# A vision tower block on eight cores: one instruction block in place of two, and a reordered front

### Which function is being tuned?

```python
def _L0_tok_ref(log_dt, Lambda, W, L):              # W is the input x: H=128, N=64, L=1024
    dt_Lambda = dt[:, None, 0] * Lambda[None, :, 0] + 1j * (dt[:, None, 1] * Lambda[None, :, 1])
    P_max = jax.lax.stop_gradient(dt_Lambda * (gt0 * (L - 1)))
    dt_Lambda_neg = dt_Lambda * (1 - 2 * gt0)
    num = jnp.exp(dt_Lambda_neg) - 1
    den = jnp.exp(dt_Lambda_neg * L) - 1
    Wc = Wc * num * _reciprocal(den * Lam, EPS)
    P = dt_Lambda[..., None] * pos - P_max[..., None]
    K = jnp.einsum('chn,hnl->chl', Wc, jnp.exp(P))
    return K.real.astype(jnp.float32)
...
    W_q = jnp.sum(alphas * bases.astype(x.dtype), axis=0)      # _L0_ffn_ref, K=4 bases of 1024x1024
    return jnp.einsum('bsi,oi->bso', x, W_q)
...
    h = _L0_tok_ref(L0_tok_log_dt, L0_tok_Lambda, x, 1024)
    h = jnp.concatenate([jnp.broadcast_to(cls_tok, (h.shape[0], 1, h.shape[2])), h], axis=1)
    h = h + _L0_attn_ref(_layernorm(h, axis=-1), L0_attn_wq, L0_attn_wk, L0_attn_wv, L0_attn_wo)
    h = h + _L0_ffn_ref(_layernorm(h, axis=-1), L0_ffn_bases, L0_ffn_alphas)
    return h
```

### What does the change do?

- Both parts are put in one block; what the meeting between them ensured is now ensured by semaphore waits (for `cv`, `kp`, the memsets of `pr`, the first statistics, the low part of panel 2).
- GpSimd computes the phases of A ahead of the picks (the operands of the weight chunks). The magnitudes are multiplied into A1 and A2 in quarters: A1 on VectorE and A2 on GpSimd, the first quarter ahead of the steps, the others ahead of steps 1, 4 and 7. Before, GpSimd did both, whole, ahead of the steps.
- VectorE rounds the phases of C through two PSUM tiles and squares `lam` early. ScalarE takes A's absolute value and first sine earlier among its weight copies.
- In the steps: weight chunks 6 and 7 follow steps 2 and 5 (before: 0 and 2), the panels are loaded after steps 0 and 1 (before: 2 and 6), turned rows and their high parts have steps of their own, w1 is copied after step 5 and w0 after step 9, and VectorE subtracts the low part of w1 ahead of step 9. GpSimd subtracts that of w0 behind the steps (before: VectorE w0, GpSimd w1).
- The low parts of the last turned rows come after the transformer's first statistics.

```diff
--- before.py
+++ after.py
@@ -99,7 +99,7 @@
...
-def prelude(nc, mem, io):
+def prelude(nc, mem, io, block, scope):
@@ -108,17 +108,22 @@
...
     START = (0, 2 * QUARTER - 1, 3 * QUARTER - 1)
-    SQUARE, NORM, TURN_ROWS, HIGH, RSTD = 1, 2, 4, 5, 5
-    LOW_AFTER = 9
+    SQUARE, NORM, RSTD = 1, 2, 5
+    TURN_AFTER = (8, 11, STEPS - 1)
+    HIGH_AFTER = (8, 12, STEPS - 1)
+    LOW_AFTER = 11
     after = lambda i, lag: [t for t, first in enumerate(START) if min(first + lag, STEPS - 1) == i]
     before = lambda i, lag: [t for t, first in enumerate(START) if min(first + lag, STEPS) == i]
-    PANEL_AFTER = (2, 6)
-    SPLIT_AFTER = (6, 10)
-    CHUNK_AFTER = {0: LATE, 2: LATE + 1}
-    STORE_AFTER = 3
+    PANEL_AFTER = (0, 1)
+    SPLIT_AFTER = (9, 5)
+    SECOND_LOW_AFTER = 9
+    CHUNK_AFTER = {2: LATE, 5: LATE + 1}
+    STORE_AFTER = {1: 2, 6: 3}
+    ROWS_AFTER = {4: 0, 9: 1, 12: 2}
+    A_QUARTERS = {1: 1, 4: 2, 7: 3}
     with ExitStack() as ctx:
         sb = lambda n, s, d=F32: ctx.enter_context(nc.sbuf_tensor(n, s, d))
-        sem = lambda n: ctx.enter_context(nc.semaphore(n))
+        sem = lambda n: scope.enter_context(nc.semaphore(n))
         NE = ND + NC + NA
@@ -227,7 +232,8 @@
...
         scaled = sem("p_scaled")
-        a_scaled = sem("p_a_scaled")
+        a1_scaled = sem("p_a1_scaled")
+        a2_scaled = sem("p_a2_scaled")
         chain = sem("p_vector_chain")
@@ -250,7 +256,8 @@
...
         low_ready = sem("p_low_ready")
-        block = ctx.enter_context(nc.Block())
+        p1_low = sem("p_second_panel_low")
+        mem["tokens_multiplied"], mem["tokens_evicted"], mem["early_low"], mem["rows_turned"] = multiplied, evicted, low_ready, turned
@@ -311,7 +318,6 @@
...
             sp.dma_start(mem["xc"][:], io["cls"].partition_broadcast(P)).then_inc(mem["xc_loaded"], 16)
-            store_weights(2)
@@ -328,10 +334,10 @@
...
                 sp.dma_start(dst, xk[i % XK].rearrange("r (q p) -> r q p", p=NBT)).then_inc(tok_stored[i % XK], 16)
-                if i == STORE_AFTER:
-                    store_weights(3)
-                if i % QUARTER == 0 and i > 0:
-                    load_quarter(i // QUARTER - 1)
+                if i in STORE_AFTER:
+                    store_weights(STORE_AFTER[i])
+                if i in ROWS_AFTER:
+                    load_quarter(ROWS_AFTER[i])
                 if i in PANEL_AFTER:
@@ -361,16 +367,15 @@
...
+            pool.wait_ge(turns_ready, 1)
+            G_.tensor_tensor(grid(A2, NA), *outer(turns[:], "A"), ALU.mult).then_inc(a_phase, 1)
+
+            pool.wait_ge(a_round, 1)
+            G_.tensor_tensor(A2, A2, whole[:, 0:SZ["A"]], ALU.subtract).then_inc(a_reduced, 1)
             pool.wait_ge(parts_ready, 1)
...
             make_pick(range(2, CHUNKS))
-            pool.wait_ge(turns_ready, 1)
-            G_.tensor_tensor(grid(A2, NA), *outer(turns[:], "A"), ALU.mult).then_inc(a_phase, 1)
             load_bases(NBASE)
-            pool.wait_ge(a_round, 1)
-            G_.tensor_tensor(A2, A2, whole[:, 0:SZ["A"]], ALU.subtract).then_inc(a_reduced, 1)
             load_bases(NBASE + 1)
@@ -380,11 +385,14 @@
...
             G_.tensor_tensor(D2, D2, mpart("D"), ALU.mult).then_inc(scaled, 1)
-            for t in range(2):
-                pool.wait_ge(a_sin, t + 1)
-                G_.tensor_tensor((A1[:], A2)[t], (A1[:], A2)[t], mpart("A"), ALU.mult).then_inc(a_scaled, 1)
+
+            def scale_a2(quarter):
+                v = a_cut(A2, quarter)
+                G_.tensor_tensor(v, v, a_cut(mpart("A"), quarter), ALU.mult).then_inc(a2_scaled, 1)
+
+            pool.wait_ge(a_sin, 2)
+            scale_a2(0)
             pool.wait_ge(scaled, 3)
-            pool.wait_ge(a_scaled, 2)
@@ -396,16 +404,21 @@
...
                 norm_parts(i)
+                if i in A_QUARTERS:
+                    scale_a2(A_QUARTERS[i])
                 need(pool, multiplied, i - DEEP + 1)
+                if i % (STEPS // A_CUTS) == 0:
+                    pool.wait_ge(a2_scaled, i // (STEPS // A_CUTS) + 1)
                 G_.tensor_tensor(b_view(B2[i % DEEP]), *b_product(C2, D2, i), ALU.mult).then_inc(b2_ready, 1)
...
             pool.wait_ge(mem["split_high"], 2)
-            G_.tensor_tensor(mem["w1"][:, 1].rearrange("p i n -> p (i n)"), mem["stage"][1][:],
-                             mem["w1"][:, 0].rearrange("p i n -> p (i n)").bitcast(F32),
-                             ALU.subtract).then_inc(mem["split_low"], 1)
+            pool.wait_ge(p1_low, 1)
+            G_.tensor_tensor(mem["w0"][:, 1].rearrange("p i n -> p (i n)"), mem["stage"][0][:],
+                             mem["w0"][:, 0].rearrange("p i n -> p (i n)").bitcast(F32),
+                             ALU.subtract).then_inc(mem["split_low"], 2)
@@ -445,6 +458,8 @@
...
             nc.scalar.activation(D1a[:], D2, ACT.Abs).then_inc(d_abs, 1)
+            act.wait_ge(a_reduced, 1)
+            nc.scalar.activation(A1[:], A2, ACT.Abs).then_inc(a_abs, 1)
             copy_weights(0)
@@ -454,17 +469,19 @@
...
             copy_weights(1)
-            act.wait_ge(a_reduced, 1)
-            nc.scalar.activation(A1[:], A2, ACT.Abs).then_inc(a_abs, 1)
             act.wait_ge(a_abs, 1)
+            nc.scalar.activation(A1[:], A1[:], ACT.Sin, scale=-TURN, bias=signs[:, 6:7]).then_inc(a_sin, 1)
             copy_weights(2)
-            nc.scalar.activation(A1[:], A1[:], ACT.Sin, scale=-TURN, bias=signs[:, 6:7]).then_inc(a_sin, 1)
-            copy_weights(3)
             nc.scalar.activation(A2, A2, ACT.Sin, scale=TURN).then_inc(a_sin, 1)
-            for n in range(4, LATE):
+            for n in range(3, LATE):
                 copy_weights(n)
-            n_var = [0]
+            def high_parts(t):
+                for half in range(2):
+                    act.wait_ge(turned, 2 * t + half + 1)
+                    high, _, source = tile_parts(t, half)
+                    nc.scalar.activation(high, source, ACT.Copy).then_inc(high_ready, 1)
+
             for i in range(STEPS):
@@ -472,6 +489,8 @@
...
                     copy_weights(CHUNK_AFTER[i])
+                if i in HIGH_AFTER[:2]:
+                    high_parts(HIGH_AFTER.index(i))
                 for t in after(i, 0):
@@ -500,19 +519,16 @@
...
                                          bias=bias[r]).then_inc(rows_ready, 1)
-                for t in after(i, HIGH):
-                    for half in range(2):
-                        act.wait_ge(turned, 2 * t + half + 1)
-                        high, _, source = tile_parts(t, half)
-                        nc.scalar.activation(high, source, ACT.Copy).then_inc(high_ready, 1)
                 if i in SPLIT_AFTER:
...
                         act.wait_ge(scaled, 3)
-                        act.wait_ge(a_scaled, 2)
+                        act.wait_ge(a1_scaled, A_CUTS)
+                        act.wait_ge(a2_scaled, A_CUTS)
                     nc.scalar.activation(mem[f"w{k}"][:, 0].rearrange("p i n -> p (i n)"), mem["stage"][k][:],
                                          ACT.Copy).then_inc(mem["split_high"], 1)
+            high_parts(2)
@@ -542,10 +558,13 @@
...
             turns_p = pG[:, 0:H]
+            V.tensor_tensor(lam2[:, 0:1], lam[:, 0:1], lam[:, 0:1], ALU.mult)
+            V.tensor_tensor(lam2[:, 1:2], lam[:, 1:2], lam[:, 1:2], ALU.mult)
             link(V.tensor_scalar(turns_p, a[:, 1, :], 1.0 / TWO_PI, None, ALU.mult))
-            k_d, k_y, k_c = whole[:, 2048:3072], whole[:, 3072:3584], whole[:, 3584:4608]
-            k_a = whole[:, 0:SZ["A"]]
+            V.tensor_tensor(lam2[:, 0:1], lam2[:, 0:1], lam2[:, 1:2], ALU.add)
+
+            k_d, k_y = whole[:, 2048:3072], whole[:, 3072:3584]
             link(V.tensor_tensor(grid(pD[:], ND), *outer(turns_p, "D"), ALU.mult))
@@ -555,6 +574,8 @@
...
             last.then_inc(parts_ready, 1)
+            dve.wait_ge(a_phase, 1)
+            V.tensor_scalar(whole[:, 0:SZ["A"]], A2, MAGIC, MAGIC, ALU.add, ALU.subtract).then_inc(a_round, 1)
             link(V.tensor_scalar(k_d, pD[:], MAGIC, MAGIC, ALU.add, ALU.subtract))
@@ -567,21 +588,18 @@
...
             link(V.tensor_tensor(grid(f_c, NC), *outer(turns_p, "C"), ALU.mult))
-            link(V.tensor_scalar(k_c, f_c, MAGIC, MAGIC, ALU.add, ALU.subtract))
-            link(V.tensor_tensor(f_c, f_c, k_c, ALU.subtract))
+            halves = [f_c[:, 512 * k:512 * k + 512] for k in range(2)]
+            V.tensor_scalar(pU[:], halves[0], MAGIC, MAGIC, ALU.add, ALU.subtract)
+            link(V.tensor_scalar(pG[:], halves[1], MAGIC, MAGIC, ALU.add, ALU.subtract))
+            V.tensor_tensor(halves[0], halves[0], pU[:], ALU.subtract)
+            link(V.tensor_tensor(halves[1], halves[1], pG[:], ALU.subtract))
             for k, t in enumerate((C1, C2)):
                 V.scalar_tensor_tensor(t[:], f_c, signs[:, 4 + k:5 + k], f_c, ALU.mult, ALU.max).then_inc(c_phase, 1)
-            dve.wait_ge(a_phase, 1)
```

(54 more changed lines are left out.)

### What did one profiled run look like?

One profiled execution on the slowest core, in us unless ns is written; L12 is line 12 of the kernel. 1 busy time (PEld: TensorE's weight loads), 2 busy tenths in 40 slices (PEclk: granted clock), 3 DMA queues, 4 the chain that ended last, 5 costly groups with the idle time before them and its releaser, 6 DMA issues.

```text
span 355.8 us, 7645 instructions; the slowest of 8 cores (350.5 to 355.8 us)
## 1 busy us (share of the span) xinstructions
PE 281.1 (79%) x3084; PEld 250.5 (70%) x3084; DVE 219.3 (62%) x365; ACT 165.0 (46%) x446; POOL 156.2 (44%) x112
## 2 busy tenths in 40 slices
PE   0244509747499999999985889988898499989996
PEld 0244509736399998888863588775877489889996
DVE  0999938896972376539689285593968653841111
ACT  1878614559415022234589286674867622230000
POOL 2468998979510029559797500010010500914000
PEclk9975656998769999999999699998999889999999
DMA  6933981795460295200333300000000120411111
GB/s 175 356 123 125 373 321 26 258 262 140 138 252 0 97 325 189 101 0 2 119 118 120 111 10 3 0 2 0 2 2 2 15 105 0 135 46 46 46 44 46
DMA packets 17203, 37.66 MB, mean 106 GB/s; under 512 B 9840, under 2 KB 12432, under 8 KB 13840
## 3 DMA queue, kind: packets, MB, share of 16 engines
q1 hardware_dynamic: 15872, 28.76, 25.2%
q0 software_dynamic: 1152, 8.39, 6.8%
q10 hardware_dynamic: 144, 0.02, 0.0%
HBM read 24.57 MB, written 8.40 MB: 93 GB/s over the span
## 4 chain that ended last, share of the span: by engine, by line
PE 53%; DVE 10%; issue 4%; POOL 3%; ACT 2%; DVEq 0%; POOLq 0%; ACTq 0%
PE pI L1251 26%; PE pT L1251 12%; PE pS L1340 3%; DVE pr L1193 3%; PE pS L1251 3%; PE pO L1368 3%; PE pT L1351 2%; DVE tl L1181 2%; DVE xn L1138 2%; POOL wsum L1016 2%; DVE ecls L1203 1%; PE pT L1282 1%; PE pI L1313 1%; DVE x L1236 1%; DVE ob L1209 1%
## 5 line engine op out<-in xcount | busy, mean ns | idle before, releaser
L1086 ACT ACTIVATE pr<-pr,top 128x128 f32<-128x128 f32 x128 | 49.5, 392 | 9.2 <-DVE top L1197 9.2
L669 PE MATMUL pW<-pick,base 128*128 128x32 bf16 x768 | 21.4, 184 | 28.6 <-POOL pick L361 15.2
L669 PEld LDWEIGHTS pW<-pick,base 128*128 128x128 bf16 x768 | 20.7, 101 | 29.2 <-POOL pick L361 15.2
L1251 PE MATMUL pI<-w,th 128*128 128x256 f32 x176 | 34.8, 297 | 2.9 <-DVE x L1236 2.9
L1038 POOL TENSOR_TENSOR rs<-rs,rope 128x512 f32<-128x512 f32 x10 | 20.7, 2074 | 36.7 <-DVE KT L1153 27.1
L690 PE MATMUL pW<-work 128*64 128x64 f32 x512 | 21.2, 244 | 18.4 <-DVE work L649 9.9
L1236 DVE TENSOR_TENSOR x<-pI,x 128x256 f32<-128x256 f32 x36 | 14.8, 411 | 30.5 <-PE pI L1251 30.4
L1098 ACT ACTIVATE pt<-pT 128x512 f32<-128x512 f32 x32 | 18.9, 590 | 31.6 <-PE pT L1351 31.5
L690 PEld LDWEIGHTS pW<-work 128*64 128x64 f32 x512 | 19.3, 157 | 19.8 <-issue 14.7
L1193 DVE TENSOR_TENSOR pr<-pS,mask 128x512 f32<-128x512 f32 x32 | 21.8, 682 | 16.9 <-PE pS L1340 16.9
L1251 PE MATMUL pI<-wh,th 128*128 128x256 f32 x84 | 25.5, 304 | 8.4 <-DVE tl L1181 6.6
(11 more groups left out here) (236 smaller groups left out, 867.3 us busy)
## 6 DMA issues: line engine op xcount, KB each, us to landing
stage<-in_panels SPq DMA_DIRECT2D x10, 1024.0 KB, 6.2
base<-in_bases POOLq DMA_DIRECT2D x8, 1024.0 KB, 9.9
wf<-wfs SPq DMA_DIRECT2D x4, 1024.0 KB, 8.1
stage<-wf SPq DMA_DIRECT2D x4, 1024.0 KB, 4.8
x<-x_tok SPq DMA_DIRECT2D x4, 512.0 KB, 9.3
out_tokens<-x SPq DMA_DIRECT2D x16, 128.0 KB, 1.9
x_tok<-xk SPq DMA_DIRECT2D x10, 128.0 KB, 3.0
wfs<-x_tok SPq DMA_DIRECT2D x2, 512.0 KB, 5.3
```

Source lines behind the costliest of these rows:

```text
L669: last = nc.tensor.matmul(pW[n % 2 if n < LATE else 1][:, i, OB * b:OB * (b + 1)], base[n % NBASE][:, b, P * i:P * (i + 1)], pick[:, NPART ...
L1086: last = nc.scalar.activation(v, v, ACT.Exp, scale=-1.0, bias=top[par][:, 4 * j + m:4 * j + m + 1], accum_out=sums[par][:, 4 * j + m:4 * j ...
L1251: last = nc.tensor.matmul(out, lhs(a, i), rhs(b, i), start=(i == blocks.start and k == 0), stop=(i == blocks.stop - 1 and k == 2))
```

### How fast was the old version?

| what | value |
|---|---|
| time, median of 3 runs | 357.05 us (356.7 to 358.35) |
| profiled execution: its own time | 357.62 us |
| profiled execution: span of the slowest core, of all cores | 355.8 us, 350.5 to 355.8 us |
| mean granted TensorE clock of the cores | 0.903 to 0.913 |
| busy: TensorE (PE) | 281.1 us, 79% |
| busy: VectorE (DVE) | 219.3 us, 62% |
| busy: ScalarE (ACT) | 165.0 us, 46% |
| busy: GpSimd (POOL) | 156.2 us, 44% |
| one token step on VectorE: L645, L646, L649 | 0.70, 0.68, 0.69 us |
| one token step on GpSimd: L401, L402 | 1.07, 1.05 us |
| 20 to 30 us: PE, DVE, ACT, POOL busy; granted clock | 3.11, 9.89, 7.70, 5.12 us; 0.59 |
| 50 to 60 us | 6.27, 6.61, 1.97, 8.78 us; 0.53 |
| 70 to 80 us | 4.71, 9.26, 5.66, 7.44 us; 0.99 |
| 92 to 98 us | 1.94, 5.67, 1.38, 2.05 us; 0.78 |
| 122 to 150 us (28 us) | 28.00, 16.22, 5.76, 15.03 us; 1.00 |

### What happened to the run time?

Faster: a run takes 1.6% less time than it did.

The changed kernel takes 351.62 us (median of 4 runs, 351.4 to 352.26), the kernel before 357.58 us (median of 4, 356.7 to 358.35). The ratio is 0.9837, 95% interval 0.9807 to 0.9867: faster by 6.0 us. Where ratios are given, executions in which the cores of one die were slower at a lower granted clock (one of the run with A's phases behind the picks, one of the run with the loads apart and the last quarter on GpSimd, and two of the kernel before beside it) are left out. The profiled execution has a span of 349.7 us on its slowest core (343.5 to 349.7 over the cores), and a mean granted clock of 0.921 to 0.946 where it was 0.903 to 0.913.

The account below looks back on a forecast made before the run. GpSimd and VectorE were taken to bound the front and token steps, TensorE nearly all the waits from 97.71 us on. 8.5 - 5.5 + 3.7 = 6.7 us gained, so 350.4 us, range 346.0 to 355.5.

Parts of the forecast that it names:

- The first token matmul 8.5 us earlier: Front: most of GpSimd's 9.0 us scaling of A1 and A2 leaves the stretch before the steps; 8.5 us off.
- A's earlier phases on GpSimd: Front: GpSimd's subtraction of A, which held a VectorE operation 4.44 us, comes earlier; counted within the 8.5 us.
- VectorE's small chain: Front: VectorE operations held 4.44 us behind GpSimd's subtraction of A were to start some 4 us earlier.
- the later picks: Front: operands of the weight chunks come later; no size of its own, named as a way to a slower time.
- The steps 5.5 us longer: Token steps: deferred work returns, with no slack beside 2.07 us of VectorE work per step; loop grows about 5.5 us.
- VectorE's quarters: Token steps: VectorE gets three quarters of A1's scaling, 0.6 us each.
- w1's low part: Token steps: VectorE's subtraction for the second panel, about 2.1 us without GpSimd in its way.
- mutual blocking: Token steps: VectorE and GpSimd delay each other on operands in SBUF, about 1.5 us added.
- The end 3.7 us shorter: Behind the steps: class products wait about 4.7 us, for GpSimd's 4.55 us subtraction, instead of 8.4 us; 3.7 us less.
- Nothing counted for the clock: Class products: 24 matmuls ran 5.46 us at a low clock; no gain was counted for it.
- The strongest way to the other side: Steps: SBUF blocking in most steps, stalled evictions, late weight chunks; loop grows some 15 us, giving 360 us; slower 0.06.
- The row load that was issued a step later: Token steps: it would stall evictions; part of the slower case of some 15 us, no size of its own.

### Why the prediction came out right, and which of its terms were off

**What made the kernel faster.** The main cause is that the magnitudes of A are multiplied in by quarters, of which one stands ahead of the token steps. With A scaled whole on GpSimd again and everything else as changed, the kernel took 0.9958 of the time before instead of 0.9837: 4.3 of the 6.0 us were gone, and from the exponential of `dt` to the first token matmul it took 46.20 us instead of 39.15. The second cause is the end. With the two blocks, both low parts of the panels behind the steps, and the low parts of the last rows ahead of the meeting, it took 0.9896: 2.1 us gone, though the intervals of the two ratios still touch (0.9859 to 0.9934 against 0.9807 to 0.9867). The two undone separately account for 6.4 us, the gain of 6.0 within the intervals. What the single block alone gives was not measured.

**The first token matmul 8.5 us earlier.** It came 6.7 us earlier, counted from the exponential of `dt` (45.86 to 39.15 us, medians of the cores). The mechanism was right: GpSimd's 9.0 us of scaling, of which 1.26 us are left. The size was too large, and the term that failed is the order. The prediction counted A's earlier phases on GpSimd as a help, and VectorE's small chain as free some 4 us earlier. They are no help: with the quarters undone and the phases early, the front was as long as before (46.20 against 45.86 us), and with the phases late and the quarters kept, the first token matmul came 2.5 us earlier still (36.63 us). Two things were pushed back. VectorE's small chain moved its wait and kept most of it: an operation of 0.16 us was held 3.46 us behind GpSimd's product of A at the start, on all eight cores, and VectorE had no gap from there to its first sum, for which the first token matmul waited on six cores. And the picks came later, and with them TensorE's weight chunks, which now end within 1 us of the first token matmul on all cores. The prediction named the later picks and gave them no price of their own.

**The steps 5.5 us longer.** They grew by 4.6 us (37.99 to 42.60). The sum was near, its parts were not. The prediction took 1.8 us for VectorE's quarters, 2.1 us for w1's low part and 1.5 us for mutual blocking. The quarters as a whole cost 1.5 us in the steps (with A scaled whole they took 41.05 us), the end's part, w1's low part on VectorE, 1.9 us (with the end as before they took 40.69 us); the other 1.2 us were not isolated. What was mis-seen is the form of the blocking. It is no small surcharge on each operation but one long wait: the last quarter of A1, 0.7 us of work, took 2.9 to 7.0 us on seven of the eight cores. GpSimd ran its products back to back, and VectorE's multiplication, both of whose operands lie in SBUF, came in once GpSimd paused, on six of the seven; on the seventh (2.9 us) GpSimd's gap was under 0.1 us. GpSimd paused when it was three steps ahead of TensorE, which itself waited for VectorE. The Trainium skill, "SBUF — State Buffer", section "SBUF: two separate sides", states that a VectorE operation with two SBUF inputs and a GpSimd operation that reads SBUF take the shared port pair as an exclusive lock, for a whole instruction, whichever starts first. The trace agrees that they exclude each other, and shows more: on one core VectorE's multiplication was passed over at four boundaries between GpSimd operations in a row. It is not always so: the quarter ahead of step 4 took 0.88 to 0.90 us on all eight cores, coming in at the first boundary. What decides it is not shown. VectorE's products with an operand in PSUM took 0.67 to 0.70 us beside the same GpSimd products.

Taking this wait away did not shorten the steps. With the quarter moved to GpSimd they took 42.47 us, with the panel loads put apart 43.66, and with both 45.28, where w1's low part took 7.6 us on every core. What shortened them, besides scaling A whole, was w1's low part behind the steps: to 40.69 us with the end as before, though the quarter was still held 5 us on six cores, and to 40.96 us with the quarter on GpSimd besides. VectorE's part of the steps fell from 40.7 us to 38.9 and 38.2 us in these two runs, and to 37.4 us with the loads apart as well, still 2 us above the 35.5 of before. GpSimd's added work is the likely floor of these 2 us (four pieces of 1.27 us in the steps, and on the fastest core it never paused for over 1.2 us), but no run took it away. The other wait in this stretch is ScalarE's for the store of a token tile, 3.6 to 5.0 us on four cores of the changed kernel and about 1.7 and 5.7 us on a fifth. It came of the two panel loads of 1 MB that now follow each other on the queue: with them apart it was gone. Neither wait has a price of its own: with the one gone, the other took its place.

**The end 3.7 us shorter.** From GpSimd's panel half to the first class product it was 8.38 us and is 4.65 us: 3.7 us, as predicted. The class products wait for GpSimd's 4.55 us and nothing else. From the last token matmul it is 6.20 to 3.68 us, since TensorE used to finish later behind GpSimd's start than it does now.

**Nothing counted for the clock.** Behind the first class product the kernel gained 1.2 us (257.2 to 256.0 us, medians of the cores, which spread over 254.7 to 258.4 us), for which the prediction had no term. The clock of the class products is one part that can be seen. Before, the time from the first class product to the first turned rows was 4.6 to 5.3 us on all eight cores; now it is 2.8 to 3.0 us on four of them and 4.2 to 5.3 us on the others. Stretches of core 2, before and then after (busy time and instruction count of PE, PEld, DVE, ACT, POOL; granted clock; DMA share; GB/s); the class products start at 94.69 and at 88.78 us:

```profile
85.00:95.00 10.00, 4.75 (x61) 4.15 (x57) 9.16 (x8) 5.21 (x12) 5.23 (x4) 0.56 0.52 144
95.00:105.00 10.00, 10.00 (x68) 10.00 (x68) 5.99 (x14) 1.79 (x4) 1.10 (x2) 0.76 0.60 224
```

```profile
85.00:95.00 10.00, 7.40 (x65) 7.11 (x63) 5.84 (x13) 3.47 (x7) 4.89 (x5) 1.00 0.68 208
```

The granted clock was 0.56 and 0.76 around the class products before, and is 1.00 after. TensorE had paused 3.70 us ahead of them on this core before, and 1.88 us after. The shorter pause alone does not explain it: core 4 of the changed kernel paused 1.87 us and still ran its class products at the lower clock.

```profile
91.45:96.90 5.45, 5.45 (x25) 5.45 (x26) 2.82 (x7) 0.00 (x0) 0.72 (x3) 0.50 0.74 203
```

Nor does the clock of the class products explain all of the 1.2 us. With the end as before put back alone, the rest behind the first class product was 257.2 us again instead of 256.0, and the stretch to the first turned rows 4.1 to 5.3 us. But with the quarter on GpSimd and w1's low part behind the steps, that stretch took 4.2 to 5.2 us on all eight cores, and the rest was 256.0 us all the same. The cause of these 1.2 us stays open.

**The sum.** Predicted 8.5 - 5.5 + 3.7 = 6.7 us; measured on the same steps 6.7 - 4.6 + 2.5 + 1.2 = 5.8 us, timed 6.0 us. That the total came so near is partly luck: the start was put 1.8 us too high, the loss in the steps 0.9 us too high, and the 1.2 us behind the first class product stood in no term. The strongest way to the other side, deferred work that blocks VectorE and GpSimd in most steps and costs 15 us, did not come: the long wait struck once in the steps. The row load that was issued a step later cost ScalarE 2.3 us at most, no more than its longest wait for rows before (2.5 us).

### What carries over to other kernels?

Move preparation into a pipeline piece by piece, just ahead of the steps that need it: the pieces here gave 7.0 us in front and cost 1.5 us inside. But do not put a VectorE operation with both operands in SBUF into a loop in which GpSimd runs without a pause; put an operand in PSUM, or place it where GpSimd is waiting anyway (neither was tried for these two operations; w1's low part behind the steps made the steps shorter and the end longer, and the whole no faster). Before a wait is taken out, look at what stands beside it: here the quarter's wait and the store's wait, each taken out alone, left the steps as long or longer. When work moves to an earlier place, look at what it will hold there: 0.16 us of VectorE's chain became 3.46. And read a start from all cores, counted from a common event, not from the slowest core's clock.

### What did the runs show of the hardware?

- A VectorE operation with both inputs in SBUF was held through whole runs of GpSimd operations: 7.55 to 7.58 us for one of 2.28 us, on all eight cores, with the panel loads apart and the last quarter on GpSimd. Such an operation also holds GpSimd: in the changed kernel a product of 1.06 us took 2.79 us while VectorE's 2.28 us ran.
- A store of 128 KB took some 8.7 us to land behind two loads and a store of 1 MB each on the same queue, where the median of these stores on the page of the changed kernel is 3.0 us. In the changed kernel, core 4, the tile of step 2 is stored at 51.60 us and frees its buffer for step 5 at 60.33:

```profile
51.60 0.80 SPq L336 DMA_DIRECT2D x_tok<-xk  x1
```

```profile
60.33 0.38 ACT L489 ACTIVATE xk<-pW 128x256 f32<-128x256 f32 x1 [3.57 <-DMA x_tok<-xk]
```

- The first input of the kernel landed so that its exponential began between 4.3 and 8.8 us into the span, and differed by up to 3.4 us between the cores of one execution before the change. That moves the start of a core by more than half of what this change gives.
